# A graph layer on one core: block loads cut into four and interleaved with the region loads

### What is the reference?

```python
h = maximum(layernorm(x, axis=-1), 0)            # x: 8192 x 128 float32
deg(A) = sum(A, axis=1, keepdims=True)           # adj: 8192 x 8192 float32
X_in  = (adj   / where(deg(adj)   > 0, deg(adj),   1)) @ h @ W_in     # W: 128 x 128
X_out = (adj.T / where(deg(adj.T) > 0, deg(adj.T), 1)) @ h @ W_out
out = x + X_in + X_out
```

### What does the change do?

A natural block is loaded in four transfers of 256 KB, one for each row `q` of a partition's four. The sixteen transfers of a region no longer follow its block in a burst: three go behind each of the block's four pieces, twelve in all, and the other four go one behind each piece of the next block. The wait for the region's buffer now stands behind the block's first piece. The semaphore of a block counts four transfers.

```diff
-            eng.wait_ge(loaded, 16 * (per_panel * p + chunk[1] // BUFS + 1))
+            eng.wait_ge(loaded, 16 * Q * (per_panel * p + chunk[1] // BUFS + 1))
...
             def load_block(p, b):
 
                 chunk = ROW_ORDER[b]
+                fresh, rest = REGION_AFTER.get(b), REGION_AFTER.get(b - 1)
                 kind, i = chunk
...
                 first_col = BW * block_of(chunk)
-                sp.dma_start(block_buffer(chunk), adj_panels[p][:, :, first_col:first_col + BW]).then_inc(loaded, 16)
-
-            def load_region(p, j):
+                for q in range(Q):
+                    sp.dma_start(block_buffer(chunk)[:, q], adj_panels[p][:, q, first_col:first_col + BW]).then_inc(loaded, 16)
+                    if rest is not None:
+                        load_pieces(p, rest, 3 * Q + q, 3 * Q + q + 1)
+                    if fresh is not None:
+                        load_pieces(p, fresh, 3 * q, 3 * q + 3)
+
+            def load_pieces(p, j, first, end):
 
                 turn = REGIONS * p + j
-                wait(sp, col_t_done, REGION_TILES * (turn - 1))
-                first_col = REGION * QUAD_REGIONS[j]
-                for q in range(Q):
-                    for a in (0, 2, 1, 3):
-                        quad = first_col + SPAN * a
-                        sp.dma_start(squares[S * a:S * a + S, turn % BUFS, Q * q:Q * q + Q],
-                                     adj_squares[p][:, q, :, quad:quad + SPAN]).then_inc(squares_loaded[turn % BUFS], 16)
+                if first == 0:
+                    wait(sp, col_t_done, REGION_TILES * (turn - 1))
+                for n in range(first, end):
+                    q, a = n // Q, (0, 2, 1, 3)[n % Q]
+                    quad = REGION * QUAD_REGIONS[j] + SPAN * a
+                    sp.dma_start(squares[S * a:S * a + S, turn % BUFS, Q * q:Q * q + Q],
+                                 adj_squares[p][:, q, :, quad:quad + SPAN]).then_inc(squares_loaded[turn % BUFS], 16)
 
             load_x(0)
             for b in range(BLOCKS):
                 load_block(0, b)
                 if b == 0:
                     load_x(1)
-                if b in REGION_AFTER:
-                    load_region(0, REGION_AFTER[b])
                 if b in (0, 1):
                     load_x(b + 2)
...
                 for b in range(BLOCKS):
                     load_block(p, b)
-                    if b in REGION_AFTER:
-                        load_region(p, REGION_AFTER[b])
```

### Where does the old version spend its time?

How to read it: one execution, slowest core, us unless ns; L and a number is a source line. 1 busy time by engine, 2 the same in 40 slices (tenths; PEclk the granted TensorE clock), 3 DMA queues, 4 the chain that set the end, 5 groups by cost and what they waited for, 6 DMA issues and landing times.

```text
span 1702.3 us, 27861 instructions
## 1 busy us (share of the span) xinstructions
PE 1647.5 (97%) x7936; PEld 1404.7 (83%) x7936; DVE 1332.6 (78%) x2362; ACT 1290.2 (76%) x4152; POOL 1317.8 (77%) x1094
## 2 busy tenths in 40 slices
PE   4889999999999999999999999999999999999997
PEld 3667888888888888888888888888888888888876
DVE  6998777787777877777787878777787777877775
ACT  4777877777777777777777778777777777777663
POOL 3667888888788787888878788787878878787774
PEclk9999999999999999999999999999999999999998
DMA  9999999999899989999898999989899998999983
GB/s 286 302 299 288 317 275 280 280 289 297 252 310 266 292 261 297 294 272 289 264 305 266 289 291 265 289 272 290 282 276 302 269 285 271 290 288 270 291 253 106
DMA packets 361691, 474.94 MB, mean 279 GB/s; under 512 B 29249, under 2 KB 218945, under 8 KB 361537
## 3 DMA queue, kind: packets, MB, share of 16 engines
q1 hardware_dynamic: 343680, 456.76, 89.4%
q10 hardware_dynamic: 17856, 16.39, 3.2%
HBM read 456.52 MB, written 16.52 MB: 278 GB/s over the span
## 4 chain that ended last, share of the span: by engine, by line
PE 90%; DVE 4%; issue 2%; ACTq 1%; ACT 1%; SPq 1%; POOL 1%; DMA 0%; DVEq 0%
PE out L531 13%; PE out L533 13%; PE out L532 13%; PE col_t L446 9%; PE out2b L509 7%; PE out2b L515 7%; PE out2b L512 7%; PE out2a L509 7%; PE out2a L515 6%; PE out2a L512 6%; DVE acc L740 2%; ACTq L580 1%; PE proj L460 1%; DVE col_t L858 1%; PE proj L475 1%
## 5 line engine op out<-in xcount | busy, mean ns | idle before, releaser
L413 POOL TENSOR_TENSOR row_lo<-quad_nat,row_hi 128x512 fp32r<-128x512 f32 x640 | 817.4, 1302 | 233.3 <-ACT row_hi L634 232.9
L874 DVE TENSOR_TENSOR col_lo<-col_t,col_hi 128x512 fp32r<-128x512 f32 x1024 | 698.8, 682 | 349.9 <-ACT col_hi L644 347.9
L644 ACT ACTIVATE col_hi<-col_t 128x512 fp32r<-128x512 f32 x1024 | 608.1, 594 | 345.2 <-PE col_t L446 316.8
L413 POOL TENSOR_TENSOR row_lo<-plain_nat,row_hi 128x512 fp32r<-128x512 f32 x384 | 492.2, 1303 | 136.3 <-ACT row_hi L634 136.3
L531 PE MATMUL out<-col_hi,h_hi 128*128 128x512 f32 x1024 | 437.9, 428 | 27.6 <-DVE col_lo L874 23.5
L858 DVE STREAM_TRANSPOSE col_t<-squares 128x512 f32<-128x512 f32 x640 | 456.1, 713 | 5.9 <-DMA squares<-in_adj 5.9
L446 PE MATMUL col_t<-ident,plain_nat 128*128 128x128 f32 x1536 | 418.1, 273 | 9.6 <-DMA plain_nat<-in_adj 9.6
L634 ACT ACTIVATE row_hi<-quad_nat 128x512 fp32r<-128x512 f32 x640 | 400.9, 626 | 24.7 <-PE out2a L515 10.2
L533 PE MATMUL out<-col_hi,h_lo 128*128 128x512 f32 x1024 | 406.3, 397 | 0.0
L532 PE MATMUL out<-col_lo,h_hi 128*128 128x512 f32 x1024 | 400.3, 391 | 0.0
L446 PEld LDWEIGHTS col_t<-ident,plain_nat 128*128 128x128 f32 x1536 | 305.5, 199 | 24.1 <-issue 9.5
(11 more groups left out here) (68 smaller groups left out, 1292.9 us busy)
## 6 DMA issues: line engine op xcount, KB each, us to landing
squares<-in_adj SPq DMA_DIRECT2D x1280, 128.0 KB, 4.3
quad_nat<-in_adj SPq DMA_DIRECT2D x160, 1024.0 KB, 6.9
plain_nat<-in_adj SPq DMA_DIRECT2D x96, 1024.0 KB, 8.4
rows<-in_x ACTq DMA_DIRECT2D x16, 256.0 KB, 3.5
hp_hi<-h_hi_rows SPq DMA_DIRECT2D x15, 256.0 KB, 3.5
hp_lo<-h_lo_rows SPq DMA_DIRECT2D x15, 256.0 KB, 4.4
y_rows<-rows ACTq DMA_DIRECT2D x15, 256.0 KB, 4.2
acc<-in_x SPq DMA_DIRECT2D x40, 64.0 KB, 4.9
```

Of the source, the lines that this page charges most:

```text
L413: nc.gpsimd.tensor_tensor(row_lo[:, k % RING, :], row_tile(k), row_hi[:, k % RING, :].bitcast(F32), ALU.subtract).then_inc(row_lo_done, 1)
L644: nc.scalar.activation(col_hi[:, slot, :], col_t[k % RING][:, :], ACT.Copy, accum_out=colsum[:, t, half:half + 1]).then_inc(col_hi_done, 1)
L874: nc.vector.tensor_tensor(col_lo[:, slot, :], col_t[k % RING][:, :], col_hi[:, slot, :].bitcast(F32), ALU.subtract).then_inc(col_lo_done, 1)
```

### How long did it take before?

| | |
|---|---|
| time, median of 3 runs | 1707.98 us (1705.29 to 1709.82) |
| the profiled execution | 1704.13 us, span 1702.3 us, granted clock 0.994 |
| TensorE busy | 1647.5 us, 97% |
| VectorE, GpSimd, ScalarE busy | 1332.6, 1317.8, 1290.2 us |
| chain that ended last | TensorE 90%, VectorE 4% |
| DMA | 474.94 MB, mean 279 GB/s |
| block transfers | 1024 KB each, 6.9 (quad) and 8.4 us (plain) to landing, median |
| region transfers | 128 KB each, 4.3 us to landing, median |
| engines' waits for a load of `adj`, longest | TensorE for block 0 9.6 us, VectorE for a region 5.9 us |
| SyncE's waits for a region's buffer | 257.8 us in total, 61 times |
| VectorE in slices 2 and 3 of 40 (42.6 us each) | 90% busy or more |

### What happened to the run time?

New time over old: 1.0879, so slower.

1857.37 us (median of four runs, 1848.47 to 1869.58) against 1708.58 us before: the ratio is 1.0879, 95% interval 1.0808 to 1.095. The kernel is 149 us slower, where 5 us were forecast. Every median here is of runs in the faster of two states that runs show; one run of the late order with split blocks (1821.94 us) was in the slower one and is left out.

What follows compares the result with a forecast made beforehand. The prediction took TensorE to bound the kernel. To the 1708.58 us before it added 5 us lost at the start and nothing for block 0's later landing or the later panels: 1713 us, range 1706 to 1725.

Steps and rivals of the forecast that it cites:

- Direction: Whole kernel: slower 0.50, within 0.3% 0.42, faster by over 0.3% 0.08.
- The start: First panel: first region whole at 23 to 26 us, 4 to 7 us later; 5 us counted as lost to the end.
- The later panels: Later panels: a block's last three pieces stand some 8 us later; buffers are double, so nothing was counted.
- a bad case: Later panels: a stall of 1 us a panel in 15 panels would give 1728 us.
- Smoother transfers have nothing to take away: Later panels: TensorE bounds the kernel and few engines stand for loads, so smoother transfers gain nothing there.
- The strongest way to be not slower: First panel: the last four transfers land at once and VectorE's spare time takes up the rest, leaving 1708 us.
- The split: At the start, issues of about 0.47 us each: 16 take 7.5 us, later 8 with block 1's pieces take 3.8 us.

Runs made afterwards that it cites:

- the late order with split blocks: Against the late order with whole blocks (issued where the change issues a block's last piece), each block goes in four pieces, all four together there: 1793.39 us, ratio 1.0477.

### Why was the prediction wrong?

**The cause.** The change made loads late, and then slower. Taken apart in order, the medians are: 1708.58 us before; 1713.73 with blocks split and all else in the old order (+5); 1793.39 with the split and the late places of the last pieces, not alternated (+80); 1857.37 with the alternation (+64). The largest part comes with the late issue, and does so with whole blocks too (1790.09 us, 82 us over before); some of that may be slower transfers, since there too a block stands between a region's transfers and the rate for the same DMA share is lower (281 GB/s over share, 298 with only the blocks split). The second is that block pieces (128 partitions) and region transfers (32 partitions), one after the other in one queue, move together at 254 to 262 GB/s, where a burst of blocks moves at 377 and a burst of a region at 259.

**Direction.** Slower was forecast at 0.5 and came out; the size, +5 us, missed by a factor of thirty, and most of the loss came where the forecast counted nothing.

**The start.** The step said that the first region's last transfers would leave by 20.9 us and land 2.1 to 5.0 us later, so that the first transposition would come 4 to 7 us late. The issues were right (20.64). The landing was mis-sized: 7.6 us, and the transposition came 8.8 us late. The price was mis-sized with it: from 20 to 150 us TensorE ran 415 instructions, 474 before, which at the rate of before is 16 us in the first panel, an estimate, and not 5.

**The later panels, the step that failed.** The prediction saw that a block's last three pieces would stand some 8 us behind, and counted nothing, since the buffers are double; it set aside 1 us a panel as a bad case. A panel took 9.0 us more, 109.7 in place of 100.75, by this delay, the second one below and slower transfers together. The timeline after, around a plain block with a region, and then the same block before:

```profile
1084.17 0.43 SPq L363 DMA_DIRECT2D plain_nat<-in_adj  x1
1089.61 1.28 SPq L377 DMA_DIRECT2D squares<-in_adj  x3
...
1094.72 0.43 SPq L363 DMA_DIRECT2D plain_nat<-in_adj  x1
...
1102.90 0.36 PE L448 MATMUL col_t<-ident,plain_nat 128*128 128x128 f32 x1 [2.06 <-DMA plain_nat<-in_adj]
```

```profile
887.53 0.86 SPq L361 DMA_DIRECT2D plain_nat<-in_adj  x1
894.20 7.44 SPq L371 DMA_DIRECT2D squares<-in_adj  x16
...
905.27 0.27 PE L446 MATMUL col_t<-ident,plain_nat 128*128 128x128 f32 x1
```

The first piece leaves at 1084.17, the last 10.5 us later: 5.0 us behind the region's wait, the rest behind its transfers. It lands after another 8.04 us, 18.6 us after the first piece left, and TensorE stands 2.06 us for it. In the kernel before, the same block left whole in 0.86 us (887.53), only then came the region's wait (its transfers at 894.20), and TensorE began on the block at 905.27. So the two buffers gave this load 17.7 us from its issue to its first use, and the wait, the queue and the landing together took more.

A second delay in the later panels was not in the forecast: a region's last four transfers stand behind the next block's wait for its own buffer. In the same panel the first twelve had left by 1038.53 us, the next block's first piece left at 1041.63, and the region's last transfer left at 1044.87 and landed 6.77 us later, with VectorE standing 2.15 us for it. With all sixteen transfers within one block the kernel took 1776.9 us, 80 us less than the change; with these four alone held back it took 1755.21, 41 us more than with the split alone.

The Trainium skill, DMA: Bandwidth & Descriptors, "Queues, rings and completion order", says that each DMA engine takes the descriptors of a ring in their order. By that rule what is issued behind a region is taken up behind it, and the trace agrees: the piece above stood behind nine region transfers and landed 8.04 us after its issue, where with the split alone a plain block's piece landed after 4.8 us in the median.

**"Smoother transfers have nothing to take away", but they had something to add.** The sum took what a transfer costs as fixed, whatever stands beside it. With alternation in 260 to 1600 us the DMA share is 1.03 and the rate 258 GB/s: the queue, at a share of 0.93 and 282 GB/s before, has little room left in which to make a late load good. A control shows that the alternation does harm without a wait for a region's buffer: with regions at blocks where that buffer is free, bursts took 1715.14 us and alternation 1782.72.

The Trainium skill, SBUF — State Buffer, "Door 1: The DMA port swizzle", says that a transfer's bandwidth depends on how many of 16 ports its partitions reach; by its mapping a group of 32 partitions, as a region's transfer has it, reaches half of them. The trace agrees in direction (259 GB/s for regions, 377 for blocks), but the two kinds differ in size and in row length too (128 KB in rows of 1 KB against 256 KB in rows of 2 KB). That the two together fall to a region's pace for that reason, no run here shows, and why alternation is slower stays open.

**The strongest way to be not slower**, that the last transfers land at once and VectorE makes up the rest, did not come about: VectorE stood 16 times for region transfers, 78.0 us in all and 14.4 us of it in the first panel.

**The split**, of which the prediction counted only the issues at the start, was harmless in the later panels: 6492 TensorE instructions from 260 to 1600 us with the split alone, 6491 before. The 5 us that this kernel is slower fall before 260 us, where the next loads of `x` stand behind the region too. The Trainium skill, DMA: Bandwidth & Descriptors, "Rules for kernel authors", asks for 128 partitions and at least 1 MiB a transfer for the highest bandwidth; pieces of 256 KB in a row lost no time here from 260 to 1600 us.

### What carries over to other kernels?

In one in-order queue, ask of each load when its last byte is issued and what stands ahead of it: a wait or a burst put between the pieces of a load that is needed soon delays all of it. Two buffers are no reason to count nothing: read from the trace how long before its first use a load is issued (17.7 us here), and set the new wait, queue and landing against it. Be wary of alternating two kinds of transfer, as here to 32 and to 128 partitions; in bursts each ran at its own rate. A DMA queue that is 93% busy under a TensorE-bound kernel has little room, so price a new order by landing times under that load and not by the shortest ones.

### What was not expected of the hardware?

Blocks and region transfers, alternated, moved together at about the rate of the region transfers alone (254 to 262 GB/s against 307 worked out from 377 and 259 in bursts). And a stall costs more than itself: after TensorE had stood for a block, busy 0.83 of 2.8 us, its granted clock was 0.55 in the mean of the next 3.8 us, nearly all of them at the lower of its levels, 2.4 and 1.2 GHz. The changed kernel's stretches, each with the busy us of PE, PEld, DVE, ACT and POOL (instructions), then granted clock, DMA share and GB/s:

```profile
1086.00:1094.00 8.00, 8.00 (x41) 6.90 (x41) 6.44 (x11) 6.17 (x20) 6.40 (x6) 1.00 1.07 296
1100.00:1102.80 2.80, 0.83 (x4) 0.35 (x2) 1.52 (x3) 0.68 (x4) 1.28 (x1) 1.00 1.10 243
1102.80:1106.60 3.80, 3.70 (x11) 2.93 (x12) 0.71 (x2) 2.14 (x7) 1.33 (x2) 0.55 1.08 279
```

At the full clock 41 TensorE instructions take 8.0 us, so the 11 of the last stretch would have taken 2.1 us and took 3.7, an estimate of 1.6 us lost on top of the stall. From 260 to 1600 us the mean granted clock was 0.98 in the changed kernel and 1.00 with the split alone, so at most some 27 us of the loss, 2% of 1340 us, came by way of the clock, an estimate.
